# Layer norms by group with bn_stats, and a first convolution tile that waits for its parts group by group

### Which function is being tuned?

```python
def _layernorm(x, axis=-1, eps=1e-05):
    m = jnp.mean(x, axis=axis, keepdims=True)
    v = jnp.var(x, axis=axis, keepdims=True)
    return (x - m) / jnp.sqrt(v + eps)
...
h = jnp.maximum(_layernorm(x), 0.0)
x = x + _L0_gnn_ref(h, ...)    # W_in, 3 x (h + relu(gcn_conv(h))), W_out
h = jnp.maximum(_layernorm(x), 0.0)
x = x + _L1_gnn_ref(h, ...)    # gcn_conv(W1), PReLU, gcn_conv(W2)
h = jnp.maximum(_layernorm(x), 0.0)
x = x + _L2_gnn_ref(h, ...)    # messages, gates, update; ends in:
#   h = x + update
#   return (h - mu) * rsqrt(var + 1e-05) * ln_g + ln_b
h = jnp.maximum(_layernorm(x), 0.0)
x = x + _L3_gnn_ref(h, ...)    # 4 heads: h + sum of w * v along the edges
```

### What does the change do?

The moments of a layer norm are taken by bn_stats, one per tile of 96 columns: behind each group of the dense product that makes the data (`behind`), or inside the loop of the fifth convolution. bn_stats leaves the mean and the spread of the even and of the odd columns, which `invert_spreads` joins for all tiles. Centring and scaling then go group by group, two groups ahead of the dense product that reads them (`ahead`), and TensorE waits for one group at a time. After the first layer's output ReLU moves into ScalarE's move to hT. The norm at the end of the edge network is scaled by ScalarE tile by tile, and VectorE multiplies by ln_g, adds to X and measures again, group by group. The parts of a convolution are counted up by group, and its first tile waits for each group just before it uses it.

```diff
-                pe.wait_ge(parts_ready, 1)
+                pe.wait_ge(parts_ready, GROUPS)
                 pe.wait_ge(lists_kept, 2 * SETS)
...
-            def dense(h_in, ws):
+            def dense(h_in, ws, by_group=False):
                 w_all = W[:, w_0:w_0 + len(ws), :].rearrange("p n f -> p (n f)")
-                at["stage"] += 1
-                pe.wait_ge(nodes_ready, at["stage"])
+                before = at["stage"]
+                at["stage"] += GROUPS if by_group else 1
+                if not by_group:
+                    pe.wait_ge(nodes_ready, at["stage"])
                     k = at["turn"] + g
+                    if by_group:
+                        pe.wait_ge(nodes_ready, before + g + 1)
...
-                pe.wait_ge(parts_ready, n + 1)
                 m = n - 1
...
                         for s in range(lo, hi):
+                            if first(d) and s % GRP == 0:
+                                pe.wait_ge(parts_ready, n * GROUPS + s // GRP + 1)
                             mm = pe.matmul(p_e[b][:, 0:PARTS * D], blk[b][:, s * P:(s + 1) * P],
...
-                at["stage"] += 1
-                assert at["stage"] == FAST_STAGES
-                pe.wait_ge(nodes_ready, at["stage"])
+                assert at["stage"] + 1 == FAST_STAGES
                 pe.wait_ge(weights_landed, 16)
                     k = at["turn"] + g
+                    pe.wait_ge(nodes_ready, FAST_STAGES + g)
                     wait(pe, hT_ready, k - 1)
...
                 dense(H, ["W_out_T"])
-                dense(H, ["L1_gnn_W1"])
+                dense(H, ["L1_gnn_W1"], by_group=True)
                 convolution(3)
                 convolution(4)
-                dense(H, ["mW1_x", "gW1_x"])
+                dense(H, ["mW1_x", "gW1_x"], by_group=True)
                 dense(H, ["uW1_x"])
...
                     cols = min(GRP, TILES - GRP * g) * P
-                    act.activation(hT[:, k % 2, 0:cols], p_tr[k % 2][0:D, 0:cols], ACT.Copy).then_inc(hT_ready, 1)
+                    act.activation(hT[:, k % 2, 0:cols], p_tr[k % 2][0:D, 0:cols], of).then_inc(hT_ready, 1)
                     at["turn"] += 1
...
                 at["mm"] += products(GROUPS, n_w)
+            def scale_nodes():
+                at["root"] += 1
+                act.wait_ge(stats_wanted, at["root"])
+                for g in range(GROUPS):
+                    for t in tiles_of(g):
+                        op = act.activation(H[:, t, :], V[:, t, :], ACT.Identity, bias=st[:, 4, t:t + 1],
+                                            scale=st[:, 2, t:t + 1])
+                        if t == 0:
+                            op.then_inc(stats_ready, 1)
+                    op.then_inc(scaled_ready, 1)
...
                 root()
-                dense(cast=fast)
+                dense(cast=fast, of=ACT.Relu)
                 convolution(3)
...
                 root()
+                scale_nodes()
                 root()
...
-            def rsqrt(plus):
+            def rsqrt(plus, times=None):
                 at["root"] += 1
-                dve.tensor_scalar(st[:, 0, :], st[:, 0, :], plus, None, ALU.add).then_inc(stats_wanted, 1)
+                if times is None:
+                    dve.tensor_scalar(st[:, 0, :], st[:, 0, :], plus, None, ALU.add).then_inc(stats_wanted, 1)
+                else:
+                    dve.tensor_scalar(st[:, 0, :], st[:, 0, :], times, plus, ALU.mult, ALU.add).then_inc(stats_wanted, 1)
+                dve.drain()
                 dve.wait_ge(stats_ready, at["root"])
...
-            def moments(to, of, tmp, one):
-                def pair(ap):
-                    return ap.unsqueeze(2).to_broadcast([P, ap.shape[1], D])
-                dve.tensor_reduce(st[:, 3, one], of[:, one, :], AX_X, ALU.add)
-                dve.drain()
-                dve.tensor_scalar(st[:, 3, one], st[:, 3, one], 1.0 / D, None, ALU.mult)
-                dve.drain()
-                dve.tensor_tensor(to[:, one, :], of[:, one, :], pair(st[:, 3, one]), ALU.subtract)
-                dve.drain()
-                dve.tensor_tensor(tmp[:, one, :], to[:, one, :], to[:, one, :], ALU.mult)
-                dve.drain()
-                dve.tensor_reduce(st[:, 0, one], tmp[:, one, :], AX_X, ALU.add)
-                dve.drain()
-                dve.tensor_scalar(st[:, 0, one], st[:, 0, one], 1.0 / D, None, ALU.mult)
-                dve.drain()
-            def norm(to, of, tmp, relu=False, centred=False):
-                if not centred:
-                    moments(to, of, tmp, slice(0, TILES))
-                rsqrt(1e-5)
-                if relu:
-                    dve.scalar_tensor_tensor(out=to[:, :, :], in0=to[:, :, :], scalar=0.0, in1=per_node(st[:, 2, :]),
-                                             op0=ALU.max, op1=ALU.mult).then_inc(nodes_ready, 1)
-                else:
-                    dve.tensor_tensor(to[:, :, :], to[:, :, :], per_node(st[:, 2, :]), ALU.mult)
-                dve.drain()
+            def measure(of, one):
+                dve.bn_stats(out=spread[:, one, :].rearrange("p o k -> p (o k)"),
+                             in_=of[:, one, :].rearrange("p o f -> p (o f)"))
+            def measure_group(of, g):
+                dve.drain()
+                for t in tiles_of(g):
+                    measure(of, slice(t, t + 1))
+            def invert_spreads():
+                evens, odds = spread[:, :, 1], spread[:, :, 4]
+                dve.drain()
+                dve.tensor_tensor(st[:, 3, :], evens, odds, ALU.add)
+                dve.tensor_tensor(st[:, 2, :], evens, odds, ALU.subtract)
+                dve.tensor_tensor(st[:, 0, :], spread[:, :, 2], spread[:, :, 5], ALU.add)
+                dve.drain()
+                dve.tensor_scalar(st[:, 3, :], st[:, 3, :], 0.5, None, ALU.mult)
+                dve.tensor_tensor(st[:, 2, :], st[:, 2, :], st[:, 2, :], ALU.mult)
+                dve.drain()
+                dve.scalar_tensor_tensor(out=st[:, 0, :], in0=st[:, 2, :], scalar=D / 4.0, in1=st[:, 0, :], op0=ALU.mult,
+                                         op1=ALU.add)
+                dve.drain()
+                rsqrt(1e-5, 1.0 / D)
+            def centre_tiles(g):
+                for t in tiles_of(g):
+                    op = dve.tensor_scalar(H[:, t, :], X[:, t, :], st[:, 3, t:t + 1], st[:, 2, t:t + 1], ALU.subtract,
+                                           ALU.mult)
+                op.then_inc(nodes_ready, 1)
+            def norm_group(g):
+                group = slice(GRP * g, GRP * g + len(tiles_of(g)))
+                def pair(k):
+                    return st[:, k, group].unsqueeze(2).to_broadcast([P, len(tiles_of(g)), D])
+                dve.tensor_tensor(H[:, group, :], X[:, group, :], pair(3), ALU.subtract)
+                dve.drain()
+                dve.scalar_tensor_tensor(out=H[:, group, :], in0=H[:, group, :], scalar=0.0, in1=pair(2), op0=ALU.max,
+                                         op1=ALU.mult).then_inc(nodes_ready, 1)
...
                 dve.drain()
-                dve.tensor_tensor(parts[:, group, 2, :], rest, parts[:, group, 1, :], ALU.subtract)
+                dve.tensor_tensor(parts[:, group, 2, :], rest, parts[:, group, 1, :], ALU.subtract).then_inc(parts_ready, 1)
             def dense(tos, ready=False, biases=None, factor=None, base=None, table=False,
-                      split=None, listed=False):
+                      split=None, listed=False, ahead=None, behind=None):
                     dve.sem_inc(nodes_ready, 1)
+                if ahead:
+                    ahead(0)
+                    ahead(1)
                 for g in range(GROUPS):
...
                         prepare_lists(g - LISTS_FROM)
+                    if ahead and g + 2 < GROUPS:
+                        ahead(g + 2)
+                    if behind:
+                        behind(g)
                 if split is not None:
...
+                norm_group(0)
+                norm_group(1)
                 dve.wait_ge(values_cleared, 3)
...
                     at["mm"] += 1
+                    if g + 2 < GROUPS:
+                        norm_group(g + 2)
+                dve.drain()
...
                     dve.sem_inc(nodes_ready, 1)
-                dense([X], base=X)
-                norm(H, X, T, relu=True)
+                dense([X], base=X, behind=lambda g: measure_group(X, g))
+                invert_spreads()
...
                                              op0=ALU.max, op1=ALU.add)
-                convolution(3, "L1_gnn_b1", prelu)
+                convolution(3, "L1_gnn_b1", prelu, ahead=centre_tiles)
                 dve.drain()
                     dve.drain()
-                    moments(H, X, tmp, of)
+                    for one in [of] if fast else [slice(t, t + 1) for t in range(TILES)]:
+                        measure(X, one)
                 convolution(4, "L1_gnn_b2", to_x)
                     dve.sem_inc(nodes_settled, 1)
```

(39 more changed lines are left out.)

### What did one profiled run look like?

One profiled execution on the slowest core, in us unless ns is written; L12 is line 12 of the kernel. 1 busy time (PEld: TensorE's weight loads), 2 busy tenths in 40 slices (PEclk: granted clock), 3 DMA queues, 4 the chain that ended last, 5 costly groups with the idle time before them and its releaser, 6 DMA issues.

```text
span 5936.1 us, 95155 instructions
## 1 busy us (share of the span) xinstructions
PE 4869.8 (82%) x32966; PEld 2862.4 (48%) x32966; DVE 3745.0 (63%) x6197; ACT 2501.7 (42%) x4261; POOL 2871.7 (48%) x3038
## 2 busy tenths in 40 slices
PE   5888899997999966666666666664599999999999
PEld 3777777776777743333333333333433333333334
DVE  7999723225244455555555555554689999999996
ACT  5777400001000033333333333331277777777775
POOL 3100000000000077777777777775067777777775
PEclk9999999998999987787787787776799999999997
DMA  2333486884868634444444444442011111111110
GB/s 65 141 153 153 166 267 211 268 254 135 267 209 268 209 122 130 137 130 130 137 131 130 137 131 133 134 130 74 7 51 52 57 54 52 52 52 53 57 53 21
DMA packets 296193, 759.01 MB, mean 128 GB/s; under 512 B 81000, under 2 KB 183464, under 8 KB 289704
## 3 DMA queue, kind: packets, MB, share of 16 engines
q1 hardware_dynamic: 217352, 595.36, 30.6%
q0 software_dynamic: 78624, 160.79, 9.6%
HBM read 589.77 MB, written 166.22 MB: 127 GB/s over the span
## 4 chain that ended last, share of the span: by engine, by line
PE 50%; POOL 26%; DVE 11%; issue 10%; DVEq 2%; ACT 1%; DMA 0%; SPq 0%; POOLq 0%
POOL GA L716 25%; PE p_e L1012 20%; PE p_e L1137 12%; PE p_tr L1150 10%; PE p_mm L1121 3%; PE p_mm L977 1%; DVE VA L1621 1%; DVE GA L1621 1%; POOL VA L716 1%; DVE R L1621 1%; DVE GA L1623 1%; PE p_tr L964 1%; DVE M L1621 1%; DVEq L1785 1%; PE p_tr L922 1%
## 5 line engine op out<-in xcount | busy, mean ns | idle before, releaser
L716 POOL DMA_INDIRECT GA<-table_mg,VA x1568 | 1491.5, 951 | 1925.6 <-DMA table_mg<-VA 1423.4
L2000 DVE TENSOR_TENSOR VA<-VA,p_mm 128x1024 f32<-128x1024 f32 (+1 forms) x1274 | 1418.5, 1156 | 157.9 <-POOL VA L815 144.1
L815 POOL TENSOR_SCALAR VA<-VA 128x1024 f32<-128x1024 f32 (+1 forms) x1274 | 1241.5, 993 | 485.6 <-ACT VA L1394 481.0
L1050 PE MATMUL p_e<-GA,C 128*128 128x384 f32 x896 | 558.7, 799 | 692.5 <-DMA GA<-table_mg,VA 692.5
L1394 ACT ACTIVATE VA<-p_e 128x1024 f32<-128x1024 f32 (+1 forms) x637 | 621.3, 975 | 376.7 <-PE p_e L1137 376.6
L1050 PEld LDWEIGHTS p_e<-GA,C 128*128 128x128 f32 x896 | 271.6, 318 | 955.3 <-DMA GA<-table_mg,VA 760.9
L1150 PE MATMUL p_tr<-VA,GA 128*32 128x512 f32 (+1 forms) x5096 | 659.1, 591 | 0.1
L1820 DVE TENSOR_TENSOR M<-GA,p_mm 128x1344 f32<-128x1344 f32 x112 | 174.1, 1554 | 743.8 <-ACT GA L1343 743.7
L1343 ACT ACTIVATE GA<-p_e 128x384 f32<-128x384 f32 x448 | 219.6, 490 | 997.8 <-PE p_e L1050 997.8
L1012 PE MATMUL p_e<-GA 128*128 128x288 bf16 x4802 | 608.9, 288 | 10.5 <-DVEq L1769 10.5
L1012 PE MATMUL p_e<-GA,VA 128*128 128x288 bf16 x4802 | 608.1, 287 | 11.1 <-DVEq L1769 11.1
(11 more groups left out here) (221 smaller groups left out, 7482.8 us busy)
## 6 DMA issues: line engine op xcount, KB each, us to landing
GA<-adj SPq DMA_DIRECT2D x98, 800.0 KB, 4.7
VA<-adj SPq DMA_DIRECT2D x98, 800.0 KB, 4.7
run_m<-R SPq DMA_DIRECT2D x112, 700.0 KB, 3.7
GA<-adj SPq DMA_DIRECT2D x98, 768.0 KB, 4.6
VA<-adj SPq DMA_DIRECT2D x98, 768.0 KB, 4.6
H<-adj SPq DMA_DIRECT2D x56, 896.0 KB, 5.1
adj<-GA SPq DMA_DIRECT2D x25, 1568.0 KB, 5.2
adj<-VA SPq DMA_DIRECT2D x24, 1568.0 KB, 5.2
```

The costliest lines, as they stand in the source:

```text
L716: pool.indirect_dma_start(out=to, out_offset=None, in_=of, in_offset=bass.IndirectOffsetOnAxis(ap=at, axis=0)).then_inc(s, 16)
L815: pool.tensor_scalar(e, e, HIGH, LOW, ALU.min, ALU.max).then_inc(clipped, 1)
L1050: pe.matmul(p_h[k][0:CH, 0:4 * D].rearrange("p (a f) -> p a f", a=2), C[0:CH, C_ID:C_ID + CH], G[0:CH, h, 2 * k:2 * k + 2, 0:2 * D], start ...
L2000: dve.tensor_tensor(e, e, p_mm[n % 2][:, 0:across(b)].unsqueeze(1).to_broadcast([P, 2, across(b)]), ALU.mult).then_inc(weighed, 1)
```

### How fast was the old version?

| what | us |
|---|---|
| median of 3 executions | 5940.5 |
| the profiled execution's own time | 5937.87 |
| its span in the profile | 5936.1 |
| TensorE (PE) busy | 4869.8 (82%) |
| VectorE (DVE) busy | 3745.0 (63%) |
| ScalarE (ACT) busy | 2501.7 (42%) |
| GpSimd (POOL) busy | 2871.7 (48%) |

### What was predicted before the run?

The prediction took stages to run one after another, whatever ends a stage setting the time, with only VectorE working around the norms. Its terms, -22 - 13 + 7 - 25 = -53 us, took 5940.5 to about 5887 us, range 5866 to 5909 us.

### Did it help?

The edit cost 0.51% of the run time.

The changed kernel takes 5966.6 us (median; 5954.8 to 5978.8) against 5939.1 us before, executions of both taken together: ratio 1.0051, 95% interval 1.0037 to 1.0064. It is slower by half a per cent, where 0.9% less had been forecast.

The account below looks back on a forecast made before the run.

Parts of the forecast that it names:

- the overlap: Second layer's VectorE-bound stage behind the norm: centring lengthens a group from 2.0 to 2.8 us, 6 us after overlap.
- Parts by group: Between convolutions: the first tile hides almost wholly behind the splits, 5.5 us, four times, -22 us.
- Norm before the second layer with the dense stages about it: 28.3 us becomes 4.5 us; dense stage before grows about 5 us, stage behind 6 us: -13 us.
- Norm before the edge network: Full pass of 5.1 us goes; 13 groups at 1.2 us add 15 us, VectorE bounds the dense stage: +7 us.
- The last two norms and the heads: Edge network's end and before attention: 66.8 us become roughly 38 us, dense stage before grows 4 us: -25 us.
- bn_stats at 0.25 us: VectorE's norms: one bn_stats taken at 0.25 us, as a 96-column operation takes.
- The way to the other side that was named: bn_stats on 96 columns costs 0.75 us; 147 on the path add 73 us, about 5960 us; slower 0.02.
- Centring at 0.2 us a tile: VectorE's norms: centring taken at 0.2 us per tile.

### Why was the prediction wrong?

The prediction was 5887 us (5866 to 5909), faster; measured were 5966.6 us, slower by a ratio of 1.0051 (1.0037 to 1.0064). One step turned the sign.

**The main cause, and the step that failed: the overlap.** The prediction took the norm that is spread over a dense loop as VectorE time only, added it to VectorE's other work and compared the sum with TensorE's: the stage would last as long as the busier engine. It never asked when group g + 2 is wanted. TensorE transposes group g + 1 before it multiplies group g, so on its way to product g + 1 it needs group g + 2 normed; VectorE norms group g + 2 only after it has moved product g and split an earlier group. With two groups in hand that closes a ring, and the engines take turns. In the second layer's first dense stage a group took 5.88 us: 1.67 us of product, 3.12 us of VectorE with its small waits, 1.09 us of transposes. TensorE's 33.8 us and VectorE's 31.1 us of work took 66.1 us. With a third group normed before the loop, and nothing else changed, the same work took 35.2 us. The three stretches in which a norm is spread over a dense loop (before the fourth convolution, before the edge network, at the attention heads) lost 30.8, 29.7 and 34.4 us, and the kernel took 5863.2 us, ratio to before 0.9891 (0.9862 to 0.9920). With the whole norm ahead of the loop it took 5866.7 us (0.9900). So the change is a gain of about 58 us and a ring that costs about 96 us: the span was 5913.8 us before, without the 22.3 us that a lower clock took near its end, 5856.2 us with the third group, and 5952.3 us as the change was made.

**The clock took a share in two of the stages, and none in the first.** In the second layer's first dense stage the granted clock was 0.50, the 1.2 GHz level, both in the changed kernel and with the third group, so all 31 us are waiting. In the heads' stage TensorE was busy 62.7 of 81.4 us at a clock of 0.66, and with the third group 46.7 of 47.5 us at 0.83: 16 of the 34 us are the same matmuls at a lower clock, 18 us are waiting; TensorE waited 18.6 us for the norm there in the changed kernel and 0.4 us with the third group. Behind the fifth convolution TensorE was busy 39.2 of 73.3 us at 0.65, and with the third group 28.5 of 43.6 us at 0.87: 11 of the 30 us are the clock's, 19 us are waiting. In both kernels TensorE had done nothing for 36.7 us before the heads' stage. By the Trainium skill, "TensorE: Matmul & The Clock Gate", Part 1, the gate's default state is the throttled one and activity releases it; the rows agree that the clock is low behind an idle stretch. They don't agree everywhere that activity releases it: in the second layer's stage with the third group TensorE was busy 33.0 of 35.2 us and the clock stayed at 0.50. With the transposes moved behind the product instead, VectorE dropped out of the heads' chain, but the clock stayed at 0.50 and the stage at 86.6 us: in that order TensorE's own rows at the low clock, with 0.6 us of ScalarE a group, fill it.

**The rest of the sum held in total, one term of it by luck.** It can be read in the kernel with the third group, where the ring is gone:

- Parts by group: -22 us forecast. Done alone on the kernel before, the four stretches shrink by 5.4, 5.2, 4.0 and 6.0 us: -20.6 us.
- Norm before the second layer with the dense stages about it: -13 us forecast. The stretch from the end of the third convolution to the start of the fourth is 60.0 us, against 75.0 us in the kernel before with only the parts by group: -15 us.
- Norm before the edge network: +7 us forecast, since its stage becomes VectorE-bound. From the end of the fifth convolution to the network's tables in HBM it is 43.6 against 38.3 us: +5 us. But the terms written for it don't give 7: 17.8 + 15 - 27.0 us is 5.8 us, less the 5.1 us of the full pass is about +1 us. And most of the 5.1 us did not go: TensorE's first transposes come 9.3 us after the convolution, where they came 10.5 us after it before. VectorE's zeroing of R, 2.4 us, ran beside TensorE's first transposes in the kernel before; the change leaves it between the root and the first normed group, where TensorE waits for it. The stage itself grew from 27.9 to 34.2 us. In the changed kernel the stretch was +35 us.
- The last two norms and the heads: -25 us forecast. 150.5 us against 175.1 us from the dense products behind the edge pass to attention: -25 us. In the changed kernel 185.0 us, so +10 us.
- bn_stats at 0.25 us: the trace has 248 ns for one, but four in a row take 0.74 us in the chain, 0.19 us each. The way to the other side that was named, a bn_stats of 0.75 us, didn't happen; the time ended there by a way that wasn't named.
- Centring at 0.2 us a tile: four take 0.97 us, 0.24 us each.

**What is left open.** Why the granted clock rose in the heads' stage with the third group, and behind the fifth convolution, and not in the second layer's stage, is not shown; nor is why it falls near the end of attention in some executions.

### What carries over to other kernels?

When work of one engine is spread over a loop that another engine runs through, don't only add up each engine's time: write down the order of both queues and count the groups in hand. Here the consumer transposed one group further before it multiplied the last one, and the producer had to be three groups ahead, not two. A chain that changes engine with every few rows, and busy times that add up to the stage's length, hint at a ring; one more group in hand is the test. And compare stretches of two traces between the same events, not their spans: 22 us of the difference between these two profiles lay in a clock that fell in one of them near its end.
